# Cross attention in rounds of four heads by two key tiles, with keys made two batches ahead

### Which function is being tuned?

```python
# x (32, 100, 256), cond (32, 1444, 256), mask (32, 100, 1444); 16 heads of 16
q = _w8a8_linear(x, wq, bq).reshape(B, N, H, D).transpose(0, 2, 1, 3)
k = (cond @ wk.T + bk).reshape(B, L, H, D).transpose(0, 2, 1, 3)
v = (cond @ wv.T + bv).reshape(B, L, H, D).transpose(0, 2, 1, 3)
scores = jnp.einsum('bhnd,bhld->bhnl', q, k) * inv_sqrt_d + mask[:, None]
attn = jax.nn.softmax(scores, axis=-1)
o = jnp.einsum('bhnl,bhld->bhnd', attn, v)
o = o.transpose(0, 2, 1, 3).reshape(B, N, C)
return _w8a8_linear(o, wo, bo)          # both inputs of a w8a8 product are rounded to steps of their row's maximum
```

### What was edited?

A round takes four heads by two key tiles (24 rounds a batch): eight score products fill a pair of PSUM banks, one exponential of 800 columns reads both, and the products with the values follow one round later, the last ones in round 0 of the next batch. There is one such pair instead of two single banks. The keys are made two batches ahead of the scores, and their stacking is parted into heads 0 to 7 and heads 8 to 15. The row maxima of a head are one task (`mx`) over 1444 columns in three banks of their own; the end tasks and `mr` move to the ring. ScalarE instead of VectorE moves the values out of PSUM, without their bias, which VectorE adds to the attention's output. The loop's body is four batches, run 7 times; two turns with fewer tasks stand ahead of batch 0. The table of tasks is new.

```diff
+    PAIRS = TILES // 2
+    ROUNDS = NQ * PAIRS
+    HALF = H // 2
+    BODY = 4
...
+    slots = {
+        0: (("mx", 8), ("va", 0)),
+        1: (("vp", 0), ("mx", 9)),
+        2: (("eo",), ("va", 1)),
+        3: (("vp", 1), ("ct", 0, 0), ("mx", 10), ("ex",)),
+        4: (("ey",), ("va", 2)),
+        5: (("mx", 11), ("vp", 2), ("qq",), ("va", 3)),
+        6: (("vp", 3), ("mx", 12)),
+        7: (("qx",), ("ct", 0, 1)),
+        8: (("qp",), ("ct", 1, 0), ("mx", 13), ("ct", 1, 1)),
+        9: (("va", 4), ("mx", 14)),
+        10: (("vp", 4), ("qs", 0), ("mx", 15), ("va", 5), ("ma",), ("qs", 1), ("vp", 5)),
+        11: (("ez",), ("mr", 1), ("mx", 0), ("ka", 0, 0)),
+        12: (("kp", 0, 0),),
+        13: (("ka", 0, 1), ("mx", 1)),
+        14: (("kp", 0, 1),),
+        15: (("km", 0, 0), ("mx", 2), ("ka", 1, 0), ("km", 0, 1), ("kp", 1, 0)),
+        16: (("mx", 3), ("ct", 2, 0), ("mf",)),
+        17: (("km", 1, 0), ("ka", 1, 1), ("mx", 4), ("kp", 1, 1)),
+        18: (("ct", 2, 1), ("mx", 5)),
+        19: (("km", 1, 1), ("ka", 2, 0)),
+        20: (("mx", 6), ("kp", 2, 0)),
+        21: (("ka", 2, 1), ("mx", 7), ("km", 2, 0)),
+        22: (("kp", 2, 1),),
+        23: (("mr", 0), ("km", 2, 1)),
+    }
+    timeline = [t for r in range(ROUNDS) for t in slots[r]]
...
+    def ahead_of(task):
         if task in end_tasks:
             return -1
-        if task == ("mr", 0):
-            return 1
-        return 0 if task[0] in ("mr", "u") or (task[0] in ("mh", "ml") and task[1] >= EARLY) else 1
-    ring_order = [t for t in timeline if batch_of(t) == 1 and t[0] not in ("mr", "mh", "ml", "qq", "ma", "km", "ka", "va")]
-    cur_order = [("mr", 0)] + [t for t in timeline if t[0] in ("u", "mr") and t != ("mr", 0)]
-    top_order = [("mh", n) for n in range(EARLY)] + end_tasks + [("mh", n) for n in range(EARLY, H)]
-    low_order = [("ml", n) for n in range(H)]
-    assert [t for t in timeline if t in top_order] == top_order[EARLY:] + top_order[:EARLY]
-    assert [t for t in timeline if t in low_order] == low_order[EARLY:] + low_order[:EARLY]
+        if task[0] in ("ct", "ka", "kp", "km"):
+            return 2
+        return 0 if task == ("mr", 1) or (task[0] == "mx" and task[1] >= HALF) else 1
+    whole = {"ka": "kp", "va": "vp"}
+    ring_order = [(whole.get(t[0], t[0]), *t[1:]) for t in timeline
+                  if t[0] in ("ct", "ka", "va", "mf", "qx", "qp", "qs", "mr", "eo", "ex", "ey")]
+    ring_lag = {t: 2 - ahead_of(t) for t in ring_order}
+    assert len(ring_order) % 2 == 0
...
-        unit = [ctx.enter_context(nc.psum_tensor(f"ca_unit{k}", [P, 512], F32)) for k in range(2)]
+        unit = ctx.enter_context(nc.psum_tensor("ca_unit", [P, 2, 512], F32))
         acc = ctx.enter_context(nc.psum_tensor("ca_acc", [P, 512], F32))
-        bn = Banks(nc, sems, "ca_next", ring_order, lambda t: ring_order.index(t) % 2)
-        bc = Banks(nc, sems, "ca_cur", cur_order, lambda t: cur_order.index(t) % 2)
-        bm = Banks(nc, sems, "ca_top", top_order + low_order, lambda t: int(t[0] == "ml"), lag={t: 1 for t in end_tasks})
+        bn = Banks(nc, sems, "ca_ring", ring_order, lambda t: ring_order.index(t) % 2, lag=ring_lag)
+        bu = Banks(nc, sems, "ca_unit", [("u", r) for r in range(ROUNDS)], lambda t: 0)
+        bm = Banks(nc, sems, "ca_top", [("mx", h) for h in range(H)], lambda t: 0)
...
+            def stack(b, par, half):
+                put(b, par, half, (0, 1, 2))
...
-            def step(b, par, more=True):
-                first = isinstance(b, int) and b < 2
-                if more:
-                    bn.wait_full(sp, ("ct", 2, C - 1), b)
+            def step(t, par):
+                known = isinstance(t, int)
+                if not known or 0 <= t < B - 1:
+                    if not (known and t == 0):
+                        standing_wait(sp, pv_done, ROUNDS * t, sp_passed)
+                    standing_wait(sp, mask_loaded, 16 * (t + 1), sp_passed)
+                    sp.dma_start(msk[:, 1 - par, :], one(mask, t + 1)).then_inc(mask_loaded, 16)
+                    stack(t + 1, 1 - par, 1)
+                if not known or t + 2 < B and t >= -1:
+                    standing_wait(sp, ints_done, t + 2, sp_passed)
+                    sp.dma_start(x_q[:], one(x1, t + 2)).then_inc(xq_loaded, 16)
+                if not known or t >= 1:
+                    store(t - 1)
+                    residual(t)
+                if not known or t + 3 < B:
+                    bn.wait_full(sp, ("ct", 2, C - 1), t + 2)
                     sp.sem_inc(sp_passed, 1)
-                    load_ctx(b + 1)
-                stack(b, par)
-                if more:
-                    standing_wait(sp, ints_done, b + 1, sp_passed)
-                    sp.dma_start(x_q[:], one(x1, b + 1)).then_inc(xq_loaded, 16)
-                if not first:
-                    store(b - 2)
-                if not (first and b == 0):
-                    residual(b - 1)
-                    standing_wait(sp, pv_done, UNITS * b, sp_passed)
-                if more:
-                    standing_wait(sp, mask_loaded, 16 * (b + 1), sp_passed)
-                    sp.dma_start(msk[:, 1 - par, :], one(mask, b + 1)).then_inc(mask_loaded, 16)
+                    load_ctx(t + 3)
+                if not known or t + 2 < B:
+                    if not (known and t < 0):
+                        standing_wait(sp, pv_done, ROUNDS * t + ROUNDS // 2, sp_passed)
+                    stack(t + 2, par, 0)
+                    if known and t == -2:
+                        stack(0, 0, 1)
+                        standing_wait(sp, xq_loaded, 16, sp_passed)
...
+            def turn(t, par):
+                known = isinstance(t, int)
+                for r in range(ROUNDS):
+                    if not known or 0 <= t < B or (t == B and r == 0):
+                        do_round(t, par, r)
+                    for task in slots[r]:
+                        ahead = ahead_of(task)
...
+            with eng.Fori(0, (B - 4) // BODY) as body:
+                for n in range(BODY):
+                    turn(BODY * body + (n + 1), (n + 1) % 2)
+            for t in range(B - 3, B + 1):
+                turn(t, t % 2)
...
+                elif task[0] == "vp":
+                    bank = bn.bank(task)
+                    bn.wait_full(act, task, b)
+                    t = 2 * task[1]
+                    if t == 0 and not (isinstance(b, int) and b < 2):
+                        act.wait_ge(pv_done, ROUNDS * (b - 1))
+                    def v_out(r, n0, n1):
+                        return act.activation(vaug[0:r, par, t + n0:t + n1, :, 0:DH],
+                                              ring[bank][0:r, n0 * D:n1 * D]
+                                              .rearrange("p (t h d) -> p t h d", t=n1 - n0, h=H), ACT.Copy)
+                    if rows(t + 1) == TL:
+                        v_out(TL, 0, 2).then_inc(bn.freed[bank], 1)
+                    else:
+                        v_out(TL, 0, 1)
+                        v_out(last_rows, 1, 2).then_inc(bn.freed[bank], 1)
...
-                g, t = divmod(u, TILES)
-                bank = bc.bank(("u", g, t))
-                bc.wait_full(act, ("u", g, t), b)
-                if u >= 3:
-                    act.wait_ge(pv_done, UNITS * b + u - 2)
-                act.activation(prob[0:rows(t), u % 3, :], unit[bank][0:rows(t), 0:QUAD * N], ACT.Exp)\
-                    .then_inc(bc.freed[bank], 1)
+                _, tiles = pair_of(r)
+                bu.wait_full(act, ("u", r), b)
+                if not (isinstance(b, int) and ROUNDS * b + r < 2):
+                    act.wait_ge(pv_done, ROUNDS * b + (r - 1))
+                if rows(tiles[1]) == TL:
+                    act.activation(prob[:, r % 2], unit[:, :, 0:QUAD * N], ACT.Exp).then_inc(bu.freed[0], 1)
+                else:
+                    act.activation(prob[:, r % 2, 0], unit[:, 0, 0:QUAD * N], ACT.Exp)
+                    act.activation(prob[0:last_rows, r % 2, 1], unit[0:last_rows, 1, 0:QUAD * N], ACT.Exp)\
+                        .then_inc(bu.freed[0], 1)
...
+                    bu.wait_empty(pe, ("u", r), b)
+                    def head(n, j):
+                        h, t = g * QUAD + j, tiles[n]
+                        return pe.matmul(unit[0:rows(t), n, j * N:(j + 1) * N], ks[:, par, h, t * TL:t * TL + rows(t)],
+                                         qs[:, par, h, :], start=(j == 0), stop=True, skip_group_check=True)
+                    for n in range(2):
+                        head(n, 0)
+                    with pe.If(masked[par] != 0):
+                        for n, t in enumerate(tiles):
+                            pe.matmul(unit[0:rows(t), n, 0:QUAD * N], msk[:, par, t * TL:t * TL + rows(t)], eye4,
+                                      start=False, stop=True, skip_group_check=True)
+                    for n in range(2):
+                        for j in range(1, QUAD):
```

(258 more changed lines are left out.)

109 lines of the change are left out of this document (14 added, 95 removed).

### What did one profiled run look like?

One profiled execution on the slowest core, in us unless ns is written; L12 is line 12 of the kernel. 1 busy time (PEld: TensorE's weight loads), 2 busy tenths in 40 slices (PEclk: granted clock), 3 DMA queues, 4 the chain that ended last, 5 costly groups with the idle time before them and its releaser, 6 DMA issues. The chain is left out here.

```text
span 4155.5 us, 96840 instructions
## 1 busy us (share of the span) xinstructions
PE 3690.2 (89%) x34308; PEld 2608.9 (63%) x34308; DVE 2466.9 (59%) x5717; ACT 1732.8 (42%) x3500; POOL 762.2 (18%) x785
## 2 busy tenths in 40 slices
PE   7999999994998898998998898998998899588897
PEld 6999999992555555555555555555555555367776
DVE  4444444444676675675675675666666665566654
ACT  3222322321444444454454454454454454344443
POOL 0000000003110110110010011011011010366565
PEclk9999999996998998998999998998999997689999
DMA  2000000004455355355355445445445433100000
GB/s 94 13 12 12 12 12 4 8 9 89 80 106 89 73 99 93 76 96 96 76 95 97 77 91 90 87 88 94 87 87 94 87 68 48 60 9 21 21 12 21
DMA packets 122028, 257.80 MB, mean 62 GB/s; under 512 B 18880, under 2 KB 99392, under 8 KB 118512
## 3 DMA queue, kind: packets, MB, share of 16 engines
q1 hardware_dynamic: 115968, 247.34, 31.4%
q10 hardware_dynamic: 5616, 4.23, 0.4%
HBM read 99.72 MB, written 9.83 MB: 26 GB/s over the span
## 5 line engine op out<-in xcount | busy, mean ns | idle before, releaser
L1388 DVE CUSTOM_DVE_ANT_0 ca_rowmax<-ca_rowmax,ca_msk 100x1024 f32<-100x1024 f32 (+1 forms) x1024 | 927.2, 925 | 450.5 <-PE ca_rowmax L1163 442.3
L1098 ACT ACTIVATE ca_prob<-ca_unit 128x400 f32<-128x400 f32 (+1 forms) x1536 | 759.0, 501 | 822.1 <-PE ca_unit L1283 799.9
L1163 PE MATMUL ca_rowmax<-ca_ks,ca_qs 96*100 96x512 bf16 (+1 forms) x1536 | 520.9, 409 | 146.6 <-DMA ca_ks<-ca_ks 68.5
L1283 PEld LDWEIGHTS ca_unit<-ca_qs,ca_ks 99*128 99x128 bf16 (+1 forms) x6144 | 413.3, 102 | 281.5 <-issue 177.8
L1002 POOL TENSOR_TENSOR ca_key_part<-ca_key_rest,ca_key_part 128x512 bf16<-128x512 f32 (+1 forms) x192 | 209.6, 1098 | 2031.3 <-ACT ca_key_part L1063 2031.3
L1246 PE MATMUL ca_acc<-ca_prob,ca_vaug 128*17 128x100 f32 x12288 | 576.6, 261 | 0.0
L1283 PE MATMUL ca_unit<-ca_qs,ca_ks 99*128 99x100 bf16 (+1 forms) x6144 | 569.0, 215 | 1.3 <-issue 0.3
L1136 PE MATMUL ca_ring<-ca_wvT,ca_ctxT 128*128 128x256 f32 (+1 forms) x1536 | 447.2, 423 | 0.4 <-DVE ca_vaug L1362 0.4
L1129 PE MATMUL ca_ring<-ca_ctxT,ca_wkT 128*128 128x512 f32 (+1 forms) x768 | 369.9, 606 | 3.7 <-DVE ca_key_rest L1347 1.9
L1136 PEld LDWEIGHTS ca_ring<-ca_wvT,ca_ctxT 128*128 128x128 f32 (+1 forms) x1536 | 302.4, 205 | 87.0 <-issue 28.9
L1163 PEld LDWEIGHTS ca_rowmax<-ca_ks,ca_qs 96*100 96x100 bf16 x1536 | 157.9, 129 | 313.8 <-issue 203.6
(11 more groups left out here) (282 smaller groups left out, 6281.6 us busy)
## 6 DMA issues: line engine op xcount, KB each, us to landing
ca_ks<-ca_key_part SPq DMA_DIRECT2D x768, 90.2 KB, 4.1
ca_ks<-ca_ks SPq DMA_DIRECT2D x64, 722.0 KB, 5.8
ca_ctx<-in_ctx SPq DMA_DIRECT2D x32, 1408.0 KB
ca_ks<-ca_ks SPq DMA_DIRECT2D x64, 361.0 KB, 8.8
ca_msk<-in_mask_BxSxS_ff SPq DMA_DIRECT2D x32, 564.1 KB
sa_w_stage<-in_L_attn_w_qkv SPq DMA_DIRECT2D x12, 512.0 KB, 5.0
sa_x_in<-in_x ACTq DMA_DIRECT2D x8, 400.0 KB
sa_x_res<-in_x SPq DMA_DIRECT2D x8, 400.0 KB
```

The lines of the kernel that those rows point to most:

```text
L1098: act.activation(prob[0:rows(t), u % 3, :], unit[bank][0:rows(t), 0:QUAD * N], ACT.Exp)\
L1163: last = pe.matmul(rowmax[0:N, s0:s1], qs[0:STACK, par, h, :], ks[0:STACK, par, h, s0:s1], start=True, stop=True)
L1283: return pe.matmul(unit[bank][0:rows(t), j * N:(j + 1) * N], ks[:, par, h, s], qs[:, par, h, :], start=(j == 0), stop=True, skip_group_che ...
L1388: dve.tensor_tensor_reduce(rowmax[0:N, s0:s1], rowmax[0:N, s0:s1], msk[:, par, s0:s1], 1.0, -3.0e38, ALU.add, ALU.max, top[:, bank, h:h + ...
```

### What were the times without the change?

| | |
|---|---|
| median of 3 runs | 4152.13 us (4145.47 to 4156.46) |
| profiled execution | 4157.28 us, span 4155.5 us |
| TensorE matmuls, busy | 3690.2 us, 89% of the span |
| VectorE busy | 2466.9 us, 59% |
| ScalarE busy | 1732.8 us, 42% |
| GpSimd busy | 762.2 us, 18% |
| mean granted TensorE clock | 0.921 |

### What did the forecast say?

The prediction took TensorE to bound the cross-attention loop, 2232 us of matmuls in 2480 us. Gains of about 120, 66 and 33 us, less 20 us, gave about 200 of 4152 us: 3950 us, between 3830 and 4080.

### What happened to the run time?

The edit saved 8.3% of the run time.

The changed kernel takes 3805.85 us (3802.41 to 3812.58, 4 runs) against 4152.58 us before: ratio 0.917, 95% interval 0.916 to 0.918, so 347 us less. The profiled execution spans 3804.8 us.

The account below looks back on a forecast made before the run.

Parts of the forecast that it names:

- the step that failed: Cross-attention loop: TensorE's matmuls stay as they are, so only 248 us of idle time and the clock's cost can be won.
- The wait for stacked keys: Row maxima in cross attention: keys made two batches ahead remove 68.5 us of waits and 26 times 2 us, about 120 us.
- Fewer turns back of the loop: Cross-attention loop: four batches in the body save about eight turns back, at 6.2 and 2 us each, 66 us.
- Spread tasks: Row maxima waiting for VectorE: spread tasks may save half of 66.6 us, 33 us, and some single-bank exchanges.
- The cost of the ends: Both ends of the cross-attention loop: thin turns, with single waits for the exponential, may cost 20 us.
- The slower case: Cross-attention scores: one bank pair makes TensorE wait for late exponentials, 0.5 us a round, 384 us; about 4335 us, chance 0.10.

### Why was the prediction wrong in size, and right in direction?

The prediction was 3950 us, between 3830 and 4080, and faster; measured were 3806 us against 4153 us, 347 us less where about 200 were forecast.

**The main cause, and the step that failed.** The prediction said that the change leaves TensorE's matmuls as they are, so that it can win only their idle time (248 us in the loop) and what the clock costs. The instructions are the same 34308, but their time isn't. Before, TensorE went from four score products to eight records of value products and back, 48 times a batch; after, from eight to sixteen, 24 times. A run of either kind has a cost beside its products: at full clock, from start to start, 0.29 + 0.30 us for the short pair of runs, 0.46 + 0.47 us for the long one, which does twice the work. When the changed kernel's runs were split again, with no wait, bank, branch or task added, its time went from 3806 to 3966 us: in it the longer runs are worth 160 us, the largest single part of the 347 us. By the traces of before and after, scores and values together take 4.0 us a batch less, 128 us in 32 batches: a score run of the changed kernel takes 0.54 us in the mean (13.0 / 24), more than the 0.46 us of an undisturbed one.

The trace of before had a hint: a score product there took 0.07 us from start to start (0.28 us for four), while the turning of the split queries, eight bf16 records of 100 columns in one run, took 0.40 us, 0.05 us each. The sum of busy time hid this. It counts each run to its modelled end, which overlaps the next run; 2232 us in 2480 looked like work that no order could shorten.

The cost lies at the change to and from the value products. In the traces of before and after (medians at 1200 to 3000 us) score products inside a run start 0.05 us apart, and the last one ahead of value products takes 0.14 us; a value record takes 0.08 us at most, and the last one of a run 0.18 us whatever follows it. Between products of full width no such cost shows: the last record of making the values takes 0.22 us ahead of scores, as it does inside its run, and the last context transpose 0.11 us in both places. The Trainium skill, in "TensorEngine Tiling (Array Packing)", section Key Properties, says that a change of tiling mode drains TensorE. The value products do write groups of 32 partitions with 17 columns each, four at once, and the scores the full width; splitting the runs added two changes to a round of eight score products and sixteen value records, which then took 1.16 us at full clock instead of 0.93; that is about 0.11 us for each change and agrees with that rule. What TensorE does in that time no trace here shows.

**The wait for stacked keys: right in mechanism and size.** Forecast were 120 us, from 68.5 us of waits and 2 us of slow matmuls behind each of 26 pieces. With the second copies of the keys cut to 64 columns in the old kernel, that wait was gone and the time fell by 121 us, with the granted clock of the loop up from 0.92 to 0.95; that this run also moves fewer bytes cannot be told apart from it. In the changed kernel the wait doesn't show either.

**Fewer turns back of the loop: too large.** The prediction counted 66 us for eight turns saved, at 6.2 us of stall and 2 us of slow matmuls each. The turns back did fall from 15 to 7, and each does stall TensorE, about 5 us in the changed kernel. But with a loop body of two batches instead of four the changed kernel took 3796 us against 3806, no more. With a body of four, twelve stalls of 1.5 to 3.1 us at instructions that waited for nothing recorded lie inside the body, and the sums are alike: 71 us in the loop with a body of two, 62 us with four. Against the old kernel such stalls fell from 2.97 to 2.23 us a batch, about 24 us in all. The Trainium skill, in "Runtime: NRT & Kernel Launch", section Instruction fetch mechanics, says that a taken branch out of the code at hand stalls until that code is fetched. The stalls at the turn back agree with it. Each of the twelve within the body ended 1.4 to 1.9 us after a 16 KB transfer of instruction code, so they too look like waits for code; why it came late there isn't shown by any run here.

**Spread tasks: the sum met, partly by luck.** The new table of tasks was forecast to save half of the 66.6 us that TensorE waited for VectorE, 33 us; 60 went, and 26 us of waits for ScalarE's move of the row maxima came, 34 us on balance. A head's row maxima in one task also took 10.5 instead of 11.8 us a batch, some 40 us in 32 batches, which was not in the sum; that they come from the single task was not tried by itself.

**The cost of the ends: about as forecast.** Forecast were 20 us with the waits for the exponential; the estimate from the traces is 25 us, as first to last matmul of cross attention fell by 343 us and 32 batches at the 11.5 us saved in each would be 368.

**The slower case did not come.** The prediction gave a slower end a chance of 0.10, with TensorE waiting for the exponential in each round, because one pair of banks replaced two banks. The exponential took 0.835 us, as estimated, but TensorE waited for it for 1.5 us in all the loop: the value products of the round before and the tasks lie in between.

Together: 160 of runs, 121 of stacked keys, about 34 of VectorE less ScalarE, some 40 of row maxima, 24 of stalls without a recorded cause, less 25 at the ends, is 354 against 347 us measured. The terms are not quite apart, since a higher clock shortens all products; that the sum comes so close is in part luck. The terms that the prediction had come to 154 us of it, less than the 200 forecast; what it had at nothing, the time of the products themselves, made up the rest.

### What carries over to other kernels?

Where TensorE alternates between kinds of products, read the starts of the runs and not the busy time: the distance between starts for a short and a long run gives the cost of a change, and that times the number of changes is a gain that longer runs can have. A reorder is worth that only where the waits move with it: the same longer runs, put into the old kernel with its one bank per unit and its late keys, made it 1.4% slower, and with the wait for the late keys taken out as well they gained 12 us over taking out that wait alone, too little to be clear of the noise. And a stall of TensorE can be worth more than its length, here 121 us for 68.5 us of waits.

### What did the runs show of the hardware?

- A change between full-width score products and value products in groups of 32 partitions costs about 0.11 us at full clock (1.16 against 0.93 us for the same 24 records, with two changes more). Between kinds of full width the same traces show no such cost (0.22 us for the last record of making the values ahead of scores, 0.22 us inside its run).
- Behind a stall of 3.2 us in the old kernel TensorE's granted clock was 0.50 for about five microseconds, the lower of its two levels; there the eight value records took 0.54 instead of 0.37 us. Taking out 26 such waits gave about 2 us each beyond their length.
- A longer loop body did not pay: with twice as many turns back, of 5.2 to 5.6 us each, the kernel took 3796 us against 3806 us.
